# Attention side work in other slots: linear q and k projected in the sample's own first slots, values copied by ScalarE, the image pooled elsewhere

## The diff under test

The projections of q2 and k2 (bank uses 7 to 10 before, 10 to 13 after) go from slots 18 and 20 of the iteration before to slots 0 and 3 of the sample's own, their exponentials, combinations and bf16 splits with them. The three value projections go to slots 22, 26 and 29 of the iteration before; their bias comes in as a 97th row of the second matmul, and ScalarE copies the result where VectorE added the bias. The second image half is pooled in slots 26 to 29 (before: 1 to 4 of the next iteration), and spreading, token copies and statistics come two slots earlier. SyncE writes the q2 and k2 parts near the start of the sample's own iteration.

```diff
+    VJ, EJ = 7, 10
-        w_vv = sb("w_vv", [HD, 2, 2 * D])
+        w_vv = sb("w_vv", [HD + 1, 2, 2 * D])
-        xnT = sb("xnT", [HD, 2, L])
+        xnT = sb("xnT", [HD + 1, 2, L])
...
+        for n, name in enumerate(["L0_attn_attn_qkv_b", "L0_attn_ssm_qkv_b"]):
+            loads.append((w_vv[HD:HD + 1, 1, n * D:(n + 1) * D], a[name][2 * D:3 * D].unsqueeze(0)))
...
         def project(pe, b, js):
-                        c = j - 11
-                        mm = pe.matmul(out[0:TC, 0:2 * D], xnT[:, k, c * TC:(c + 1) * TC], w_vv[:, k, :],
+                        c = j - VJ
+                        mm = pe.matmul(out[0:TC, 0:2 * D], xnT[0:HD + k, k, c * TC:(c + 1) * TC], w_vv[0:HD + k, k, :],
...
-        def v_dve(dve, b, p, js):
-            for j in js:
...
-                for n, v in enumerate((v1[p], v2[p])):
-                    ins = dve.tensor_tensor(v[:, c, :, 0:HE],
-                                            src[0:TC, n * D:(n + 1) * D].rearrange("p (h e) -> p h e", h=NH),
-                                            rows[:, V_B + n, :].rearrange("p (h e) -> p h e", h=NH), ALU.add)
+        def v_act(act, b, p, j):
+            if j == VJ:
+                need(act, av_done, AVS * (b - 1))
+                need(act, ssm_av, 9 * (b - 1))
+                act.wait_ge(ones_ok, 4)
+            act.wait_ge(A_full, AJ * b + j + 1)
+            for n, v in enumerate((v1[p], v2[p])):
+                ins = act.copy(v[:, j - VJ, :, 0:HE], Ab[j % 2][0:TC, n * D:(n + 1) * D].rearrange("p (h e) -> p h e", h=NH))
+            a_done(ins, j)
...
         pe_iteration, side:
-                if n == BEFORE + 7:
+                if n == BEFORE + 5:
                     embed(pe, q)
-                for at, js in ((12, [3, 4]), (13, [5, 6]), (18, [7, 8]), (20, [9, 10]), (22, [11, 12]), (26, [13])):
+                for at, js in ((12, [3, 4]), (13, [5, 6]), (22, [7]), (26, [8]), (29, [9]), (SLOTS, [10, 11]), (SLOTS + 3, [12, 13])):
         dve_iteration, side:
-                for t, at in ((0, BEFORE - SLOTS + 14), (1, BEFORE + 1)):
+                for t, at in ((0, (-16, -15, -14, -13)), (1, (-4, -3, -2, -1))):
                     for k in range(4):
-                        if n == at + k:
+                        if n == BEFORE + at[k]:
                             pool_x(dve, q, t, k)
-                if n == BEFORE + 5:
+                if n == BEFORE + 3:
                     spread_x(dve, q)
-                if n == BEFORE + 8:
+                if n == BEFORE + 6:
                     tokens_take(dve, q)
                     tokens_stats(dve, q)
-                if n == BEFORE + 10:
+                if n == BEFORE + 9:
                     tokens_xhat(dve, q)
-                if n == BEFORE + 18:
+                if n == 1:
                     elu_combine(dve, q, p, 0)
-                if n == BEFORE + 20:
+                if n == 4:
                     elu_combine(dve, q, p, 1)
-                if n == BEFORE + 22:
-                    v_dve(dve, q, p, [11, 12])
-                if n == BEFORE + 26:
-                    v_dve(dve, q, p, [13])
         act_iteration, side:
+                for at, j in ((22, 7), (26, 8), (29, 9)):
+                    if n == BEFORE + at:
+                        v_act(act, q, p, j)
-                if n == BEFORE + 18:
+                if n == 0:
                     elu_exp(act, q, 0)
-                if n == BEFORE + 20:
+                if n == 3:
                     elu_exp(act, q, 1)
-                for t, (at, then) in enumerate(((13, 14), (15, 16), (19, 20), (21, 22))):
+                for t, (at, then) in enumerate(((BEFORE + 13, BEFORE + 14), (BEFORE + 15, BEFORE + 16), (2, 3), (5, 6))):
...
         def sync_iteration(sp, b, p):
             if has(b + 2):
                 load_x(sp, b + 2, 0)
+            if has(b):
+                parts_to_dram(sp, b, 2)
+                parts_to_dram(sp, b, 3)
+                stack_parts(sp, b, (2, 3))
...
             if has(b - 1):
                 store_hT(sp, b - 1)
-            if has(b + 1):
-                parts_to_dram(sp, b + 1, 2)
-                parts_to_dram(sp, b + 1, 3)
-                stack_parts(sp, b + 1, (2, 3))
```

More of the change, by code:

```diff
@@ L179, in attention_stage @@
         cols = sb("cols", [HD, 26])
-        rows = sb("rows", [TC, 5, D])
+        rows = sb("rows", [TC, 3, D])
         pad = sb("pad", [TC, 1])
@@ L263, in attention_stage @@
         (QB, KB, QB2, KB2, G1, B1, SG, SB_, PB, MG, MB, QB2E, KB2E) = range(13)
-        (V_B, SO_B, OUT_B, MLP_B2) = (0, 2, 3, 4)
+        (SO_B, OUT_B, MLP_B2) = (0, 1, 2)
         WIN = 2 * (TC + WINDOW - 1)
@@ L272, in attention_stage @@
             (w_qk2[:], a["L0_attn_ssm_qkv_w"].rearrange("(k p) n -> p k n", p=HD)[:, :, 0:2 * D]),
-            (w_vv[:, :, 0:D], a["L0_attn_attn_qkv_w"].rearrange("(k p) n -> p k n", p=HD)[:, :, 2 * D:3 * D]),
-            (w_vv[:, :, D:2 * D], a["L0_attn_ssm_qkv_w"].rearrange("(k p) n -> p k n", p=HD)[:, :, 2 * D:3 * D]),
+            (w_vv[0:HD, :, 0:D], a["L0_attn_attn_qkv_w"].rearrange("(k p) n -> p k n", p=HD)[:, :, 2 * D:3 * D]),
+            (w_vv[0:HD, :, D:2 * D], a["L0_attn_ssm_qkv_w"].rearrange("(k p) n -> p k n", p=HD)[:, :, 2 * D:3 * D]),
             (w_proj[:], a["L0_attn_attn_proj_w"].rearrange("(k p) n -> p k n", p=HD)),
@@ L288, in attention_stage @@
             loads.append((vec(n), a[name][at:at + D].rearrange("(k p) -> p k", p=HD)))
-        for n, (name, at) in enumerate([("L0_attn_attn_qkv_b", 2 * D), ("L0_attn_ssm_qkv_b", 2 * D),
-                                        ("L0_attn_ssm_out_b", 0), ("L0_attn_out_b", 0), ("L0_attn_mlp_b2", 0)]):
+        for n, name in enumerate(["L0_attn_attn_qkv_b", "L0_attn_ssm_qkv_b"]):
+            loads.append((w_vv[HD:HD + 1, 1, n * D:(n + 1) * D], a[name][2 * D:3 * D].unsqueeze(0)))
+        for n, (name, at) in enumerate([("L0_attn_ssm_out_b", 0), ("L0_attn_out_b", 0), ("L0_attn_mlp_b2", 0)]):
             loads.append((rows[:, n, :], a[name][at:at + D].unsqueeze(0).to_broadcast([TC, D])))
@@ L433, in scale_xn @@
                 act.wait_ge(A_full, AJ * b + 2 + k)
-                act.activation(xnT[:, k, :], Ab[(1 + k) % 2][0:HD, 0:L], ACT.Identity, bias=vec(B1)[:, k:k + 1],
+                act.activation(xnT[0:HD, k, :], Ab[(1 + k) % 2][0:HD, 0:L], ACT.Identity, bias=vec(B1)[:, k:k + 1],
                                scale=vec(G1)[:, k:k + 1]).then_inc(A_free[(1 + k) % 2], 1)
@@ L444, in project @@
                 for k in range(2):
-                    if j < 11:
-                        w, n = (w_qk, j - 3) if j < 7 else (w_qk2, j - 7)
-                        mm = pe.matmul(out[0:HD, 0:L], w[:, k, n * HD:(n + 1) * HD], xnT[:, k, :],
+                    if j < VJ or j >= EJ:
+                        w, n = (w_qk, j - 3) if j < VJ else (w_qk2, j - EJ)
+                        mm = pe.matmul(out[0:HD, 0:L], w[:, k, n * HD:(n + 1) * HD], xnT[0:HD, k, :],
                                        start=k == 0, stop=k == 1)
                     else:
-                        c = j - 11
-                        mm = pe.matmul(out[0:TC, 0:2 * D], xnT[:, k, c * TC:(c + 1) * TC], w_vv[:, k, :],
+                        c = j - VJ
+                        mm = pe.matmul(out[0:TC, 0:2 * D], xnT[0:HD + k, k, c * TC:(c + 1) * TC], w_vv[0:HD + k, k, :],
                                        start=k == 0, stop=k == 1)
@@ L483, in first_part @@
             else:
-                act.wait_ge(A_free[1], (AJ // 2) * b + 2 + t)
-                act.wait_ge(A_free[0], (AJ // 2) * b + 3 + t)
+                act.wait_ge(A_free[0], (AJ // 2) * b + 4 + t)
+                act.wait_ge(A_free[1], (AJ // 2) * b + 4 + t)
             need(act, parts_out[(t + 2) % 4], 16 * (b + t // 2))
@@ L521, in elu_exp @@
         def elu_exp(act, b, n):
[L523 to L528, removed]
             for k in range(2):
-                j = 7 + 2 * n + k
+                need(act, A_free[k], (AJ // 2) * b + 6 * n)
+            for k in range(2):
+                j = EJ + 2 * n + k
                 act.wait_ge(A_full, AJ * b + j + 1)
@@ L548, in elu_combine @@
                                                 in1=elu_e[:, k, :], op0=ALU.add, op1=ALU.max), j)
-        def v_dve(dve, b, p, js):
-            for j in js:
[L552 to L558, removed]
-                for n, v in enumerate((v1[p], v2[p])):
-                    ins = dve.tensor_tensor(v[:, c, :, 0:HE],
-                                            src[0:TC, n * D:(n + 1) * D].rearrange("p (h e) -> p h e", h=NH),
-                                            rows[:, V_B + n, :].rearrange("p (h e) -> p h e", h=NH), ALU.add)
-                a_done(ins, j)
+        def v_act(act, b, p, j):
[7 more added lines that the diff above has]
+            a_done(ins, j)
         def s_bank(pe, b, j):
@@ L632, in times_v @@
             if r == 0:
-                pe.wait_ge(A_free[1], (AJ // 2) * (b + 1))
```

(31 more changed lines are left out.)

## The program it belongs to

```python
pooled = x.reshape(B, C, n, K, n, K).sum(axis=(3, 5))        # 12 x 224 x 224 -> 12 x 14 x 14
tokens = einsum('bcij,ce->bije', pooled, channel_weights)
xn = ln(x)
q, k, v = split(xn @ attn_qkv_w + attn_qkv_b)                # 12 heads of 16
ao = softmax(where(mask, -10000, q @ k.T * scale)) @ v       # causal window of 64
q2, k2, v2 = split(xn @ ssm_qkv_w + ssm_qkv_b)
q2 = (elu(q2) + 1.0001) * scale
k2 = elu(k2) + 1.0001
num = einsum('blhe,blhef->blhf', q2, cumsum(k2 outer v2))
den = einsum('blhe,blhe->blh', q2, cumsum(k2)) + 1e-4
so = ln((num / den) @ ssm_out_w + ssm_out_b)
x2 = x + (ao @ attn_proj_w + attn_proj_b + so) @ out_w + out_b
```

## Where the time went without the edit

| what | before |
|---|---|
| median of 3 runs | 3244.06 us (3244.0 to 3251.94) |
| profiled execution | 3247.45 us, span 3245.7 us |
| mean granted TensorE clock | 0.859 of full speed |
| TensorE busy over the span | 2641.1 us (81%) |
| VectorE / ScalarE / GpSimd busy | 1497.2 / 1177.9 / 1123.5 us |
| TensorE busy from 508 to 590 us, inside the attention stage | 77.72 of 82.00 us, clock 0.83 |
| the same, VectorE / ScalarE | 55.84 / 42.18 us |
| load of an image half | 1176.0 KB, 32 of them |

### One profiled run, no edit

One profiled execution on the slowest core, in us unless ns is written; L12 is line 12 of the kernel. 1 busy time (PEld: TensorE's weight loads), 2 busy tenths in 40 slices (PEclk: granted clock), 3 DMA queues, 4 the chain that ended last, 5 costly groups with the idle time before them and its releaser, 6 DMA issues. The chain is left out here.

```text
span 3245.7 us, 61236 instructions
## 1 busy us (share of the span) xinstructions
PE 2641.1 (81%) x17584; PEld 2066.7 (64%) x17584; DVE 1497.2 (46%) x4199; ACT 1177.9 (36%) x2996; POOL 1123.5 (35%) x1180
## 2 busy tenths in 40 slices
PE   1899999999999789843555999689997648999977
PEld 1566666666666578732334888466665636999955
DVE  2567766676676400384111333376663722333333
ACT  0455555554555322211112666311211322444411
POOL 1323322332233000104774222576651165222265
PEclk9789988997899799855667999799999568999978
DMA  4654554465455053121222433211110311111123
GB/s 100 143 113 99 135 119 95 101 136 106 105 110 103 16 200 139 58 70 50 65 65 68 119 118 118 77 50 38 40 34 8 93 53 53 49 51 51 51 59 96
DMA packets 170651, 272.09 MB, mean 84 GB/s; under 512 B 36946, under 2 KB 142653, under 8 KB 165269
## 3 DMA queue, kind: packets, MB, share of 16 engines
q1 hardware_dynamic: 142806, 221.79, 27.1%
q0 software_dynamic: 27648, 47.90, 5.2%
HBM read 161.66 MB, written 107.84 MB: 83 GB/s over the span
## 5 line engine op out<-in xcount | busy, mean ns | idle before, releaser
L604 ACT ACTIVATE a_P<-a_S,a_nmax 108x171 f32<-108x171 f32 (+1 forms) x576 | 191.2, 388 | 101.7 <-DVE a_nmax L596 99.3
L596 DVE TENSOR_REDUCE a_nmax<-a_S 108x2 f32<-108x342 f32 (+1 forms) x288 | 131.7, 464 | 196.9 <-PE a_S L584 196.4
L2092 POOL DMA_INDIRECT h_rows<-e_ys,h_pst x192 | 196.3, 1022 | 57.4 <-issue 56.5
L1669 POOL DMA_INDIRECT e_xs<-e0s_xst,e0s_pst x192 | 189.4, 986 | 64.4 <-issue 64.4
L447 PE MATMUL a_A<-a_xnT,a_w_qk 96*96 96x324 f32 x512 | 164.0, 467 | 9.4 <-DVE a_q2T L547 7.4
L1884 POOL COPY e1x_w2b<-e_w 128x576 f32 x88 | 72.0, 818 | 283.5 <-PE e1x_y L1914 268.7
L402 POOL TENSOR_TENSOR a_rstd<-a_spread_v,a_half 108x6 f32<-108x6 f32 x16 | 21.3, 1334 | 417.1 <-DVE a_spread_v L396 417.1
L626 ACT COPY a_PT<-a_T 108x342 f32<-108x342 f32 (+1 forms) x288 | 118.2, 411 | 112.8 <-PE a_T L613 66.7
L339 DVE TENSOR_REDUCE a_pooled<-a_xin 84x14 f32<-84x896 f32 x128 | 136.6, 1072 | 15.0 <-DMA a_xin<-x 15.0
L1884 POOL COPY e0x_w2b<-e_w 128x192 f32 x177 | 61.4, 347 | 236.3 <-PE e0x_y L1914 234.9
L1907 DVE TENSOR_TENSOR e1x_hid<-e1x_gate,e1x_silu 128x384 f32<-128x384 f32 x88 | 49.1, 557 | 203.6 <-PE e1x_gate L1894 203.6
(11 more groups left out here) (384 smaller groups left out, 6722.1 us busy)
## 6 DMA issues: line engine op xcount, KB each, us to landing
a_xin<-x SPq DMA_DIRECT2D x32, 1176.0 KB
a_stack<-a_parts_dram SPq DMA_DIRECT2D x224, 121.5 KB, 4.2
a_parts_dram<-a_parts SPq DMA_DIRECT2D x64, 364.5 KB, 3.5
e_xs<-m_zeros SPq DMA_DIRECT2D x16, 1062.0 KB, 5.3
e0x_xb<-e_xs SPq DMA_DIRECT2D x177, 96.0 KB, 1.9
e_ys<-e0x_yo SPq DMA_DIRECT2D x177, 96.0 KB, 1.6
a_stack<-a_parts_dram SPq DMA_DIRECT2D x32, 364.5 KB, 6.3
e_xs<-m_zeros SPq DMA_DIRECT2D x16, 528.0 KB, 5.9
```

Of the source, the lines that this page charges most:

```text
L596: dve.tensor_reduce(nmax[:, u % 3, :], Sb[u % 2][0:TC, 0:2 * w].rearrange("p (e k) -> p e k", e=2), AX.X, ALU.max, negate=True).then_inc(n ...
L604: ins = act.activation(P[u % 3][:, e, KW - w:KW], Sb[u % 2][0:TC, e * w:(e + 1) * w], ACT.Exp, bias=nmax[:, u % 3, e:e + 1])
L1669: pool.indirect_dma_start(out=mx.xs, out_offset=bass.IndirectOffsetOnAxis(ap=pst[p][:, c, k:k + 1], axis=0), in_=xst[p][:, c, :], in_offse ...
L2092: pool.indirect_dma_start(out=rows[:, c, k, :], out_offset=None, in_=mx.ys, in_offset=bass.IndirectOffsetOnAxis(ap=pst[:, c, k:k + 1], axi ...
```

## Expected

The prediction took TensorE to set the pace where the change acts. Gains of 1.8 us a sample (0.9, 0.7 and 0.2) less costs of 1.0 left 0.8, or 13 us in 16 samples: 3231 us, range 3200 to 3262.

## Measured

Slower: a run takes 5.4% more time than it did.

The change made the kernel slower. The kernel after takes 3430.76 us (median of 4 runs, 3419.83 to 3465.46), the kernel before 3248.0 us in the same series; the ratio is 1.0538, 95% interval 1.0486 to 1.059. Ratios in this document are formed from fast runs of the same rounds, so they can differ a little from the quotient of two medians (here 1.056). The forecast was 3231 us.

The account below looks back on a forecast made before the run.

Parts of the forecast that it names:

- The premise that TensorE sets the pace: Where the change acts, TensorE bounds the time; no TensorE work goes away, and 2.6 us a sample of waits can be won.
- 63.6 us a sample: Predicted sample length before the change: pooling's 88 reductions in 700 us, eight a sample, make 11 samples.
- the states' wait: TensorE's 9.8 us wait for masked states, late behind VectorE's q2 combine, should vanish: 0.9 us a sample won.
- that of scores on the last masks: TensorE's wait of new scores on the last masked tiles, 7.9 us or 0.7 a sample: 0.7 counted as won.
- The "issue" gaps: TensorE waits of 18.3 us in five gaps, one per pair of samples, said to belong to the loop and stay.
- 0.5 us where the last transposes await VectorE's normalised rows: Cost of 0.5 us a sample on TensorE at the last transposes, once the two packets of projections no longer cover them.
- 0.5 us of new waits: Cost of 0.5 us a sample at the last probability transposes and copies, which the two packets of projections had covered.
- Values to ScalarE are free: ScalarE takes the value addition from VectorE in slots without softmax, where it was said to have room.
- VectorE's 1.9 us: Value addition leaving VectorE: 20.4 us in 11 samples, 1.9 us a sample.
- Pooling among the masks is absorbed by the projections in slots 0 and 3: Four poolings of 1.07 us among the linear part's masks, beside a 1.2 MB load, should be absorbed by those projections.
- The named risk: Image half absent when pooling starts in slot 26, masks queue, TensorE waits 1.5 us a sample more: 3268 us; slower given 0.25.

## Afterwards

### Why the prediction was wrong

The main cause of the loss is the new place of the linear attention's q and k work. Moved with pooling in its old place and the values copied by VectorE it gave a ratio of 1.0505, the whole change 1.0538. It opens gaps in TensorE's work in two places of each sample, and behind them (in 25 of 27 such places from 210 to 1200 us) TensorE runs at a granted clock of 0.5 (1.2 GHz) instead of 1.0 (2.4 GHz).

- **The premise that TensorE sets the pace, so only its 2.6 us a sample of listed waits could move:** this was the step that failed. TensorE's work was taken as a fixed length. The same 7302 matmuls of the attention stage (from the first to the last addition of x2 to H) took 961.5 us instead of 855.9, as the stage's granted clock went from 0.87 to 0.80. Of 10.6 us lost a sample, 7.0 are this and 3.6 are idle time. Eight useless matmuls a sample, put where TensorE waits 3.2 us, took the ratio from 1.0538 to 1.0366. The clock already stood in the rows of before (0.859 on average), with one fall in each sample in the trace, and the prediction didn't ask what would move it. (Its 63.6 us a sample, 700 us over 11, was 61.7 by the additions to H; nothing hangs on that.) By the Trainium skill, page "TensorE: Matmul & The Clock Gate", section "HAM oscillation — how this bites in real kernels", waits that come back in every round of a loop keep sending the engine to its lower clock. The trace agrees: clock 1.00 up to the gap at 523 us, 0.62 and 0.52 in the two windows of 4 us behind it, and 0.50 behind all 14 gaps of that kind from 210 to 1200 us.
- **Gains: the states' wait (0.9 us a sample) and that of scores on the last masks (0.7):** both came. Neither is among TensorE's waits after. The "issue" gaps, ahead of a sample's first scores, that were to stay shrank too, from 18.3 us in five to 4.6 us in four.
- **"0.5 us where the last transposes await VectorE's normalised rows":** mis-sized sixfold. It measured 3.2 us, since the three normalisations took 1242 ns each and not the 372 ns that the same shape takes elsewhere. By the trace of the kernel before, VectorE's combine of q2, which the change took away, had kept them behind GpSimd's additions (around 519 us they began at 519.38, after the last addition's end at 519.25), and they took 734 ns each; and the projections gave TensorE work meanwhile. With GpSimd made to wait, the normalisations took 368 ns, the wait was 0.5 us, just as forecast, and the ratio 1.025. The Trainium skill, page "SBUF — State Buffer", section "🔬 SBUF: two separate sides", has VectorE, for some of its operations, and GpSimd share a port pair that one of them locks for a whole instruction. The runs agree: 1242 ns beside GpSimd, 368 ns without.
- **"0.5 us of new waits" on the copies of transposed probabilities:** mis-sized fourfold. The wait grew from 0.3 to 2.3 us a sample. The price was sought in slots 18 to 20, where it was indeed 0.54 us; most of it came in slots 3 to 8, where the moved exponentials and casts stand in ScalarE's queue ahead of those copies. With the casts moved on to slots 8 to 11 (additions held back and pooling in its old slots) the ratio went from 1.0261 to 1.0127.
- **Values to ScalarE are free:** right. Alone they gave 1.0008 (0.9975 to 1.0041), no gain either: VectorE's 1.9 us weren't on the path.
- **Pooling among the masks is absorbed by the projections in slots 0 and 3:** right in its terms. With the linear work moved and GpSimd's additions held back, putting the pooling back changed nothing that shows (1.0261 against 1.025). With the linear work in its old place, pooling and token work in the new slots cost 2.5% by themselves (1.026 against 1.0008). These losses don't add up; that both bring the same fall of the clock around slot 0 would explain it, but wasn't tested (with the pooling alone in its new place the stage's clock was 0.81, against 0.87).
- **The named risk, a late image half that costs 1.5 us a sample, 3268 us in all:** the direction was right, but the cause was another and the loss far larger. Pooling waited for no load from 300 to 1000 us. Only while the pipeline fills did it wait for one longer than before (at most 33.2 us against 7.9), and the first sample ends 9.7 us later.

### What to carry to other kernels

Where TensorE is busy nine tenths of the time at a mean clock below full, its busy time is not a floor: ask of each move whether it opens a gap, and price the matmuls behind the gap at the lower clock. Work that looks like load on the bottleneck may be what covers a latency. Before moving a VectorE operation in time, look at what GpSimd does in the microseconds where it lands, and before giving an in-order engine new work, look at which short copy will stand behind it; and order an engine's work by a wait, since a later slot alone delays nothing.

### What the runs showed of the hardware

- A VectorE operation of 108x192 with per-row scalars took 368 to 372 ns alone, and 1242 ns on average beside GpSimd's additions of 1.15 to 1.40 us; the additions themselves didn't take longer. In the run with the additions only moved to a later slot, the three took 868, 1299 and 1552 ns, and their row, which starts at 523.06, ends at 526.62, just behind GpSimd's last end at 526.50.
- The granted clock can stay low for long under rows that show TensorE busy. In the kernel before, six windows of 4 us from 538 us on show 0.50 to 0.51 (then 0.58), five of them at 4.00 of 4.00 us busy. What brings the clock back wasn't tested.

```profile
538.00:542.00 4.00, 4.00 (x41) 0.51 1.03 124
542.00:546.00 4.00, 3.93 (x27) 0.50 1.00 170
...
558.00:562.00 4.00, 4.00 (x13) 0.50 0.00 0
562.00:566.00 4.00, 4.00 (x18) 0.58 0.02 6
```

- The same matmul of a 96x324 tile (`w_proj`, line 797 before and 790 after) took 503 ns on average before and 666 ns after, from 300 to 1000 us. Its median in the stage was 436 ns before and 747 ns after, and its longest 853 ns in both; the code of that line is unchanged.
